# Five kinds of PSUM use in one pool of three banks: a decoder of two layers on one core

### What does this kernel compute?

```python
# 16 heads of 8 features; B = 4, S = 512, D = 128, context of 77 rows
scores = q @ k.T / sqrt(8) - slope * |i - j|;  causal;  softmax;  @ v;  @ Wo      # "alibi"
scores = q @ kc.T / sqrt(8), masked by the context's mask; softmax; @ vc; @ Wo    # "cross", 77 keys
shared(x) + sum_e gate[e] * expert_e(x)          # "moe": 1 shared and 8 routed SwiGLU, all computed densely
scores = Q @ K.T / sqrt(8); softmax; then causal; @ V                             # "late"
three rounds of slot attention over the context with a GRU update                 # "slots"
gelu(quantized(x) @ w_fc.T + b) quantized, @ w_proj.T + b                         # "quant"
```

### What was edited?

`sel_bank` is gone and `ring_bank` has three banks instead of two; eight banks are used before and after. Selections and turned maxima become uses of the ring, listed in one order with the others. A table gives each use its bank, from estimated hold times, as the bank that comes free first. Each bank has its own semaphore, raised whenever it is emptied; PE waits for the count of that bank. Waits that only served the order in `sel_bank` go: that of `select_k` for the query's copy, that of `turn_maxima` for the key copies, and that ahead of `select_q` for the finished query. Some waits take the semaphore of the bank in place of their own (`qfin_done`, `kf_done`). In the late stage ACT's copy of the selected keys goes ahead of its copy of the sums.

```diff
+HOLD = {"issue": 0.3, "max": 0.65, "turn": 0.45, "out": 0.6, "select": 1.6, "other": 1.2}
...
     def fill(n):
-        return sum((maxima_of(n, j) for j in range(4)), []) + maxima_of(n + 1, 0)
+        return sum((maxima_of(n, j) for j in range(4)), []) + maxima_of(n + 1, 0) + [("turn", n), ("qsel", n + 2)]
...
+                units = maxima_of(m, mj) if m < end else []
+                select = [("ksel", n + 2)] if j == int(short) and n + 2 < end else []
+                turn = [("turn", n + 1)] if j == 3 and n + 1 < end else []
+                if short:
+                    order += turn + units + select
+                else:
+                    order += units[:2] + select + turn + units[2:]
...
+            if n + 3 < end:
+                order.append(("qsel", n + 3))
...
+def bank_table(order):
+    free, uses, engines = [0.0] * 3, [0] * 3, {"dve": 0.0, "act": 0.0}
+    bank, nth, now = {}, {}, 0.0
+    for use in order:
...
+            k = min(range(3), key=lambda i: free[i])
+        now = max(now + HOLD["issue"], free[k])
+        by_act = use[0] == "qsel" or (use[0] == "ksel" and use[1] >= GROUPS)
+        engine = "act" if by_act else "dve"
+        took = HOLD["select"] if by_act else HOLD.get(use[0], HOLD["other"])
+        engines[engine] = free[k] = max(engines[engine], now) + took
+        bank[use], nth[use] = k, uses[k]
+        uses[k] += 1
+    return bank, nth
...
-        sel_bank = ctx.enter_context(nc.psum_tensor("sel_bank", [P, 512], F32))
-        ring_bank = ctx.enter_context(nc.psum_tensor("ring_bank", [P, 2, 512], F32))
+        ring_bank = ctx.enter_context(nc.psum_tensor("ring_bank", [P, 3, 512], F32))
...
+        bank_free = [sem(f"bank_free{k}") for k in range(3)]
+        def wait_free(eng, use):
+            eng.wait_ge(bank_free[BANK[use]], NTH[use] + 1)
...
             def take_bank(use):
-                pe.wait_ge(sm["a_free"], RING[use] + 1)
-                return ring_bank[:, RING[use] % 2]
+                if NTH[use]:
+                    pe.wait_ge(bank_free[BANK[use]], NTH[use])
+                return bank_of(use)
...
             def select_k(n):
-                pe.wait_ge(sm["qr_done"], n + 1)
-                products(sel_bank[:, 0:kw], pairs, sm["ksel_ready"])
+                products(take_bank(("ksel", n))[:, 0:kw], pairs, sm["a_ready"])
...
-            def turn_maxima(n, others):
+            def turn_maxima(n):
                 freed("max", n, MAX_UNITS[group_of(n)[0]] - 1)
-                pe.wait_ge(sm["kf_done"], others)
+                bank = take_bank(("turn", n))
...
                 if n + 3 < end:
-                    pe.wait_ge(sm["qfin_done"], n + 2)
                     select_q(n + 3)
...
# ACT, step(n)
                     exps(n, j)
+                    if j == 0 and n + 2 < end and group_of(n + 2)[0] != "alibi" and not crossing:
+                        take_k(n + 2)
                     if j == 0 and n not in (0, LATE):
                         take_sums(n - 1)
-                    if j == 0 and n + 2 < end and group_of(n + 2)[0] != "alibi" and not crossing:
-                        take_k(n + 2)
```

More of the change, by code:

```diff
@@ L244, in steps @@
         for n in range(first, end):
+            short = group_of(n)[0] == "cross"
             for j in range(4):
                 m, mj = (n + 1, j + 1) if j < 3 else (n + 2, 0)
-                if m < end:
-                    order += maxima_of(m, mj)
+                units = maxima_of(m, mj) if m < end else []
[5 more added lines that the diff above has]
+                    order += units[:2] + select + turn + units[2:]
                 if j == 1 and n > first:
@@ L251, in steps @@
                 order += batch_work(n, j)
-        return order
-    order = START + fill(0) + steps(0) + [("out", LATE - 1)]
+            if n + 3 < end:
+                order.append(("qsel", n + 3))
+        return order
+    order = [START[0], START[1], ("qsel", 0), START[2], ("ksel", 0), START[3], ("qsel", 1), ("ksel", 1)]
+    order += fill(0) + steps(0) + [("out", LATE - 1)]
     for b in range(B):
@@ L257, in ring_order @@
             order += moe_work(b, e)
+            if b == B - 1 and e in SELECTS_IN:
+                order.append(SELECTS_IN[e])
     order += fill(LATE) + steps(LATE) + [("out", 3 * GROUPS - 1)]
@@ L260, in ring_order @@
     return order + [(what, "quant", n) for what, n in QUANT_RING]
+def bank_table(order):
+    free, uses, engines = [0.0] * 3, [0] * 3, {"dve": 0.0, "act": 0.0}
+    bank, nth, now = {}, {}, 0.0
+    for use in order:
+        if use == ("out", 3 * GROUPS - 1):
+            k = 1
+        elif use == ("tokens", "slots", 3):
+            k = 0
+        elif use[1] == "quant" and use[0] in ("input", "turned"):
+            k = 1 - QUANT_RING.index((use[0], use[2])) % 2
+        else:
+            k = min(range(3), key=lambda i: free[i])
[7 more added lines that the diff above has]
+    return bank, nth
 RING_ORDER = ring_order()
 RING = {use: k for k, use in enumerate(RING_ORDER)}
+BANK, NTH = bank_table(RING_ORDER)
+LAST_SIDE = [use for use in RING_ORDER if BANK[use] == 2][-1]
 HIGH = {use: k for k, use in enumerate(
@@ L397, in decoder, with bank_of @@
         x_loaded = [sem(f"x_loaded{b}") for b in range(B)]
+        bank_free = [sem(f"bank_free{k}") for k in range(3)]
+        def bank_of(use):
+            return ring_bank[:, BANK[use]]
+        def wait_free(eng, use):
+            eng.wait_ge(bank_free[BANK[use]], NTH[use] + 1)
         def slot_bank(b):
@@ L403, in side_bank @@
         def side_bank(b):
-            last = RING["tokens", "slots", 3] % 2
-            return (sel_bank[:], sum_bank[:], ring_bank[:, 1 - last], ring_bank[:, last])[b]
+            return (ring_bank[:, 2], sum_bank[:], ring_bank[:, 1], ring_bank[:, 0])[b]
         def wait_x(eng, ph, b):
@@ L504, in keys_alone @@
                 kw = C if group_of(n)[0] == "cross" else S
-                pool.wait_ge(sm["kf_done"], n + 1)
+                wait_free(pool, ("ksel", n))
                 nc.gpsimd.tensor_tensor(
@@ L517, in step @@
                 if ph != "cross" and i == 0:
-                    pool.wait_ge(sm["a_free"], CREDIT + RING["values", ph, b] + 1)
+                    wait_free(pool, ("values", ph, b))
                 if ph == "cross" and n == GROUPS:
-                    pool.wait_ge(sm["a_free"], CREDIT + RING["c_values", ph, 0] + 1)
+                    wait_free(pool, ("c_values", ph, 0))
                 src = V[0:m, b, 0:tiles, i * GH * DH:(i + 1) * GH * DH].rearrange("p t (g d) -> p t g d", g=GH)
@@ L672, in take_q @@
                 bias = qconst[:, i:i + 1] if ph == "alibi" else zero_vec[:, 0:1]
-                act.wait_ge(sm["qsel_ready"], n + 1)
-                nc.scalar.activation(Qr[:, i], sel_bank[:], ACT.Identity, bias=bias).then_inc(sm["qr_done"], 1)
+                act.wait_ge(sm["a_ready"], RING["qsel", n] + 1)
+                nc.scalar.activation(Qr[:, i], bank_of(("qsel", n)), ACT.Identity, bias=bias)\
+                    .then_inc(bank_free[BANK["qsel", n]], 1)
             def take_k(n):
                 kw = C if group_of(n)[0] == "cross" else S
-                act.wait_ge(sm["ksel_ready"], n + 1)
-                nc.scalar.activation(Kf[:, n % 2, 0:kw], sel_bank[:, 0:kw], ACT.Identity,
-                                     bias=qconst[:, NG:NG + 1]).then_inc(sm["kf_done"], 1)
+                act.wait_ge(sm["a_ready"], RING["ksel", n] + 1)
+                nc.scalar.activation(Kf[:, n % 2, 0:kw], bank_of(("ksel", n))[:, 0:kw], ACT.Identity,
+                                     bias=qconst[:, NG:NG + 1]).then_inc(bank_free[BANK["ksel", n]], 1)
             def exps(n, j):
@@ L819, in take @@
                 def take(dst, what, n):
[L821 to L824, removed]
+                    use = (what, "quant", n)
+                    act.wait_ge(sm["a_ready"], RING[use] + 1)
+                    nc.scalar.activation(dst, bank_of(use).bitcast(BF16)[:, 0:dst.shape[-1]], ACT.Identity)\
+                        .then_inc(bank_free[BANK[use]], 1)
                 def inputs(b):
@@ L960, in gate_tops @@
                 r = slice(b * T, (b + 1) * T)
-                nc.vector.tensor_copy(logit[:, r], ring_bank[:, RING[use] % 2, 0:T * 8].rearrange("p (t e) -> p t e", t=T))\
-                    .then_inc(sm["a_free"], 1)
-                dve.wait_ge(sm["a_free"], CREDIT + RING[use] + 1)
+                nc.vector.tensor_copy(logit[:, r], bank_of(use)[:, 0:T * 8].rearrange("p (t e) -> p t e", t=T))\
+                    .then_inc(bank_free[BANK[use]], 1)
+                wait_free(dve, use)
                 for t in range(b * T, (b + 1) * T):
@@ L989, in take @@
                 what, ph, b = use
-                bank = ring_bank[:, RING[use] % 2]
+                bank = bank_of(use)
                 ready = lambda: dve.wait_ge(sm["a_ready"], RING[use] + 1)
@@ L993, in take @@
                     ready()
```

(92 more changed lines are left out.)

27 lines of the change are left out of this document (13 added, 14 removed).

### What does the profiler show before the change?

The page is one execution under the profiler, slowest core; times in us unless marked ns, Lnnn a source line. Parts: engine busy times, 40 slices in busy tenths (PEclk is TensorE's granted clock), DMA queues, the critical chain, the costliest instruction groups (busy, mean ns, idle before and its releaser), DMA issues.

```text
span 984.5 us, 17746 instructions
## 1 busy us (share of the span) xinstructions
PE 844.6 (86%) x7045; PEld 430.0 (44%) x7045; DVE 684.8 (70%) x1534; ACT 549.6 (56%) x797; POOL 386.9 (39%) x411
## 2 busy tenths in 40 slices
PE   2699999999889878999988799989989897999655
PEld 1245555555555445555655333333333332333324
DVE  4777777776565557888898777777777744446597
ACT  3255555565666554545553366656657476678444
POOL 2334344442244452200010556565756540522654
PEclk9999999999999999999998799999999899999857
DMA  9000000001000000000000000000000000000001
GB/s 279 31 1 2 1 1 2 1 1 50 1 2 2 1 1 1 1 1 2 1 1 1 1 2 1 1 1 2 1 1 1 1 1 1 0 0 1 0 1 44
DMA packets 3905, 10.97 MB, mean 11 GB/s; under 512 B 1110, under 2 KB 1622, under 8 KB 3491
## 3 DMA queue, kind: packets, MB, share of 16 engines
q1 hardware_dynamic: 3824, 9.83, 3.1%
HBM read 8.78 MB, written 1.05 MB: 10 GB/s over the span
## 4 chain that ended last, share of the span: by engine, by line
PE 59%; DVE 21%; ACT 8%; issue 5%; POOL 5%; DMA 1%; SPq 0%; POOLq 0%; DVEq 0%; ACTq 0%
PE sum_bank L1585 13%; PE ring_bank L1503 10%; PE pair_bank L1362 8%; DVE Mneg L1067 7%; PE pair_bank L1536 6%; PE sum_bank L1362 4%; PE sel_bank L1362 4%; PE ring_bank L1362 4%; ACT probs L697 2%; POOL ex L491 2%; DVE stats L930 2%; ACT O L649 1%; PE ring_bank L1594 1%; POOL probs L558 1%; PE pair_bank L1766 1%
## 5 line engine op out<-in xcount | busy, mean ns | idle before, releaser
L1067 DVE TENSOR_REDUCE Mneg<-ring_bank 128x1 f16<-128x512 f32 (+3 forms) x576 | 313.0, 577 | 97.3 <-PE ring_bank L1503 59.6
L697 ACT ACTIVATE probs<-pair_bank 128x1024 f32<-128x1024 f32 (+2 forms) x256 | 240.4, 969 | 119.0 <-PE pair_bank L1536 54.1
L506 POOL TENSOR_TENSOR probs<-Kf,c 128x2048 f16<-128x2048 f16 (+1 forms) x32 | 68.8, 2151 | 179.3 <-DVE Kf L1058 118.1
L550 POOL TENSOR_TENSOR diag<-probs,seen 128x256 f32<-128x256 f32 x128 | 92.7, 729 | 95.2 <-ACT probs L697 94.2
L1503 PE MATMUL ring_bank<-stage,Qr 128*128 128x512 f16 x256 | 97.7, 402 | 28.0 <-DVE Mneg L1067 20.5
L1503 PE MATMUL ring_bank<-probs,Qr 128*128 128x77 f16 (+4 forms) x512 | 99.2, 256 | 20.3 <-DVE Mneg L1067 13.3
L1585 PE MATMUL sum_bank<-probs,Vone 128*9 128x128 f32 (+4 forms) x1024 | 90.3, 436 | 1.5 <-ACT probs L697 1.0
L483 POOL TENSOR_TENSOR rstd<-rstd,half 128x4 f32<-128x4 f32 x24 | 24.3, 1012 | 148.8 <-DVE rstd L942 148.6
L755 ACT ACTIVATE probs<-pair_bank 128x512 f32<-128x512 f32 x72 | 42.6, 594 | 62.3 <-PE pair_bank L1362 62.3
L1536 PE MATMUL pair_bank<-Qf,stage 128*128 128x512 f16 x256 | 76.6, 384 | 0.5 <-ACT probs L697 0.5
L506 POOL TENSOR_TENSOR stage<-Kf,c 128x2048 f16<-128x2048 f16 x16 | 57.6, 3600 | 45.2 <-PE sum_bank L1362 31.3
(11 more groups left out here) (279 smaller groups left out, 1704.7 us busy)
## 6 DMA issues: line engine op xcount, KB each, us to landing
stage<-w_split_dram SPq DMA_DIRECT2D x1, 2304.0 KB, 15.3
w<-w_down_dram SPq DMA_DIRECT2D x1, 1152.0 KB, 5.0
x<-x_in_dram SPq DMA_DIRECT2D x4, 256.0 KB, 3.8
out_dram<-x SPq DMA_DIRECT2D x4, 256.0 KB, 2.1
c<-k_dram SPq DMA_DIRECT2D x1, 641.0 KB, 6.2
diag<-pen_in_dram SPq DMA_DIRECT2D x1, 616.0 KB
w<-penT_in_dram SPq DMA_DIRECT2D x1, 616.0 KB
we<-w_slots_dram SPq DMA_DIRECT2D x1, 576.0 KB, 16.2
```

What stands on the lines that cost most here:

```text
L506: nc.gpsimd.tensor_tensor(alone_of(n)[:, :, 0:kw], Kf[:, n % 2, 0:kw].unsqueeze(1).to_broadcast([P, GH, kw]), c16[:, K_HEAD:K_HEAD + GH].u ...
L550: nc.gpsimd.tensor_tensor(diag[:, u], probs[:, u].rearrange("p (r c) -> p r c", r=2)[:, :, k * P:(k + 1) * P], seen[:].unsqueeze(1).to_bro ...
L697: nc.scalar.activation(probs[:parts, (i * units + u) % slots].rearrange("p (a b) -> p a b", a=2)[:, :, 0:width], pair[:, :, 0:width], ACT. ...
L1067: last_part = nc.vector.tensor_reduce(Mneg[:, i % 2, t:t + tiles, 32 * g + M_ROW], bank[:, c:c + tiles * w].rearrange("p (t k) -> p t k", ...
```

### How long did it take before?

| | before |
|---|---|
| median of 3 runs | 990.3 us (987.46 to 997.22) |
| profiled execution | 986.61 us, span in the trace 984.5 us |
| PE busy | 844.6 us (86%) |
| DVE busy | 684.8 us (70%) |
| ACT busy | 549.6 us (56%) |
| POOL busy | 386.9 us (39%) |
| chain that ended last, by engine | PE 59%, DVE 21%, ACT 8%, issue 5%, POOL 5% |

### What did the forecast say?

PE was taken to bound attention, waiting mostly for DVE to empty the ring. Of 33.8 us waiting for reductions, 8.4 us stay in the fills; half of the remaining 30 is recovered: 990.3 - 15 = 975 us, range 962 to 991.

### What happened to the run time?

New time over old: 0.9578, so faster.

The changed kernel takes 950.3 us (median of 4 runs, 948.63 to 952.54) beside 992.3 us for the kernel before on the same chip (4 runs, 987.46 to 997.22). The ratio is 0.9578, 95% interval 0.9521 to 0.9635: 4.2% faster, 42.0 us between the medians. The two profiled executions are closer, 986.6 and 951.9 us, 34.7 us apart; the trace can only account for those.

What follows compares the result with a forecast made beforehand.

Steps and rivals of the forecast that it cites:

- What bounds the kernel: Attention stages: PE is busy 86% of the span and between waits mostly for DVE, which empties the ring.
- DVE and ACT had idle time: End of the kernel: PE's gain of 15 us reaches it, since the other two engines have slack.
- the size of the wait: Ahead of the maxima matmuls: PE stood still 38.4 us, 33.8 us of it for reductions; 15 us would be recovered.
- the two fills: At the start and ahead of late: DVE-bound runs of reductions, whose long waits, about 8.4 us, stay.
- the half: Steady steps: 15 of 30 us recovered, since selections and turned maxima also occupy the pool.
- 0.56 us on the mean: Steady steps: a wait about as long as one 577 ns reduction, which one more free bank covers.
- the 20.5 us that it gave to late: Late stage: its portion of PE's waits ahead of the maxima matmuls.
- The change removes no matmul and no copy: Whole kernel: the work stays; the maxima only get a third bank when no selection or turned maximum holds it.
- The way to the other side: Selections hold ring banks until ACT comes; 48 query copies of 0.687 us cost 33 us, giving 1008 us.

### Why was the prediction right on the way and wrong on the size?

**The main cause.** The forecast was 975 us, with a range of 962 to 991. The kernel became 42.0 us faster (992.3 to 950.3 us) because the maxima's matmuls far more often find an empty bank. With three shared banks PE waits less for DVE's reductions (ahead of the weight loads in late 15.6 us in 29 waits, 58.5 us in 121 before), and with ACT's key copy moved ahead of its copy of the sums, the key selection, which now sits in the same pool, gives its bank back in time. In late both are needed. With two banks as before and the early key copy alone, the late stage took 243.0 us against 246.1; with the pool and the late key copy 238.8; with both 224.4. That is 3.1 and 7.3 us one at a time, 21.7 us together. The late steps that hold no layer items and ran at full clock say it most plainly: 15.17 us before, 14.80 with the early key copy alone, 14.89 with the pool alone, 13.83 with both. In whole runs, the pool without the early copy gave 966.9 us, the early copy without the pool 987.4 us (beside 993.2 for the kernel before in those runs), both 950.3 us. With the changed code, but selections and turned maxima confined to a bank of their own, it was 985.0 us. In the two-bank kernel, with its waits around the selections as they were, reductions halved in length together with the early key copy brought such a step to 14.00 us; so in late hardly anything is left for the removal of those waits.

**What bounds the kernel: right, but not all of it.** The prediction said that PE sets the end in attention and that what it waits for there is mostly DVE emptying the ring. Confining the maxima to two banks again brought 35 of the 42 us back. The prediction did not see the second limit of a late step, ACT's late key copy: with the two-bank kernel's late reductions cut from 690 to 424 ns, late gained only 7.4 us, and PE waited 6.6 us there for POOL's masked diagonals, which come behind the spread of the late keys (0.2 us before). DVE and ACT had idle time, so what PE gained did reach the end, as forecast.

**The step that failed: the size of the wait.** The prediction took PE's waits from the matmul rows, 38.4 us, set 8.4 us aside for the two fills (the runs of maxima alone at the start and ahead of late), and halved the remaining 30 to get 15 us; the half was a guess. What it counted did fall by about that: its waits from 38.4 to 26.6 us, 11.8 us, and all idle time ahead of the maxima's matmuls from 48.3 to 32.3 us, 16.0 us. But the rows show only what sticks out behind a matmul drawn 0.38 us long, while the next could start after 0.21 us. At one place in a late step PE lost 0.31 us, and the matmul's row named no wait. The semaphore stands on the weight load, and ahead of the maxima's weight loads the idle time fell from 162.2 to 124.2 us, 38.0 us, against 34.7 us of the span. That a wait is 0.56 us on the mean, about as long as one reduction, fell with it: the mean was over the waits long enough to be seen. Two smaller slips: the 20.5 us that it gave to late are those of a row that holds the fill ahead of late too (11.7 us in late itself), and the sum leaves out 4.8 us of waits for the low halves of queries and keys.

**A term that was left out.** "The change removes no matmul and no copy" is true, and it led past the swap of two copies on ACT, which the diff shows and the sum put at nothing. With the pool that swap was worth 16.6 us of the 42.0 (966.9 against 950.3 us).

**The way to the other side.** The prediction named selections that hold ring banks until ACT gets to them, at 33 us. That mechanism is real, for the keys instead of the queries: with the sums copied first, PE's weight loads waited 17.0 us in late for the key copy, in 14 waits of up to 1.3 us. In the changed kernel the early copy takes it away. The query copies themselves, which the prediction named, cost little: the rows of the maxima's matmuls show 0.4 us of waits for them, those of the weight loads 8.7 us in 16 waits (5.1 us of it in cross, which took 113.7 us after 113.8), against the 33 us of that way.

**What didn't matter.** Handing out the three banks strictly in turn took 953.0 us, so the table of hold times has no effect that these runs can show.

**What stays open.** Halved reductions and the early key copy in the two-bank kernel together brought late to 231.5 us, not 224.4. Steps with layer items and one step at a lower clock hold the rest, but those two weren't separated by a run. In alibi (193.6 to 186.2 us) no run separated the depth from the removed waits around the selections; the latter cost 1.1 us there by the weight loads. And the medians are 42.0 us apart where the traced executions are 34.7 apart; the other 7.3 us are in no trace. A part may be the clock: the mean granted share was 0.940 to 0.956 in 25 of 26 further runs of the kernel before, 0.958 in the traced one, and 0.955 to 0.962 in the changed kernel; no run separates it.

### What carries over to other kernels?

Read a wait of the matrix engine on the weight loads that carry the semaphore, as the whole idle time ahead of them before and after; here the matmul rows hid up to about 0.17 us of a wait (0.38 less 0.21 us) where a 512-column matmul ran ahead of it. When buffers are pooled, look at the slowest reader of each kind of use and move its copy forward first: here one swap on ACT decided over 16.6 us. A depth of three with plain rotation did as well as a placement by estimates. The Trainium skill, in "Perfetto Trace Analysis", section "Optimization Strategy", names this sign: the same gap repeated on the engine that should be busy can mean too little PSUM. This case agrees: in late the weight loads waited 121 times for the reductions before, and 29 times with the third bank, with the late key copy as with the early one.

### What did the runs show of the hardware?

The granted clock of PE does not follow the length of a stop alone. At three places of late PE stands still for 2.5 to 2.9 us. Behind the second of them, in the two-bank kernel with halved reductions and early key copy (a stop of 2.55 us), four microseconds ran at a granted share of 0.57, from 1.2 us behind the stop on, for the most part at the lower of the two levels (1.2 and 2.4 GHz), and the step took 16.09 us; the changed kernel, behind a stop of 2.86 us, stayed at full clock and took 14.43 us. First the stretches of the two-bank kernel (length, PE, PEld, DVE, ACT and POOL busy with counts, granted clock, share of DMA, GB/s):

```profile
707.49:723.58 16.09, 16.00 (x137) 6.86 (x136) 8.15 (x22) 8.59 (x10) 8.79 (x10) 0.89 0.01 2
708.50:712.50 4.00, 4.00 (x28) 2.04 (x17) 1.60 (x4) 0.79 (x2) 0.00 (x1) 0.57 0.00 0
```

And the same step of the changed kernel:

```profile
692.42:706.85 14.43, 14.39 (x140) 6.34 (x136) 11.60 (x22) 8.84 (x11) 8.34 (x10) 1.00 0.01 3
```

The changed kernel alone shows it too: its three stops are 2.86 us long each, and over the 8 us behind them the granted share was 0.79, 1.00 and 0.79. So some 1.5 us of such a step can be the clock and not the change (an estimate: the 1.66 us between the two, less the 0.17 us by which the kernels' steps differ at full clock); over the whole of late the mean granted clock was 0.97 before and 0.98 after.
